# Masked attention, the circular attention, the combining of expert outputs and the token logits rewritten in one merged transformer kernel

## What was changed

Masked attention: keys and values are made within the sorting block of layer 1's experts, the values already multiplied by Wo (ctx @ (Wv Wo), with bv Wo + bo as one bias added to x). The queries are projected group by group inside the attention block. The mask goes into PSUM as a matmul of two rows ahead of the scores, the exponential is written straight into the block-diagonal tile, and the division by the sum is made when the result is added to x. Scores and maximum of group g+1 are issued before the output of group g. The mask is loaded to 2 partitions, not 128.

Circular attention: Wq is padded to 32 columns and four quarters of the tokens are projected into four groups of 32 PSUM partitions. The correlation matrix is made by 64 products over 32 partitions, without the trip of q and k through memory, and v by 64 products with the identity. The output rows of the 512 distinct (batch, channel) pairs are made once in y and spread over the tiles by 32 products with selector matrices.

Token logits: 8 products of 512 columns into quarters of PSUM and 8 transposes, instead of 32 products of 8 or 12 columns. Sorting: xn is stored with one partition's rows next to each other (the row lists are computed to match). Combine: the expert rows are read in the same order, each choice and each quarter into a buffer of its own; the first choice is scaled on ScalarE and added on GpSimd, the second on VectorE; after the last layer the output is stored quarter by quarter within the combine. In layer 1's attention (mLSTM) the gate preparation and the statistics of the output are put in another order.

```diff
+class ContextOfMasked:
...
+    def project_key(self, pe, c):
+        k, w = self.k, self.w
+        if c >= 2:
+            pe.wait_ge(self.k_out, c - 1)
+        k.nc.tensor.matmul(k.bank[2 + c % 2][:], w.w[:, 1, :], k.ctxT[:, c * CH:(c + 1) * CH], start=True, stop=True).then_inc(self.k_done, 1)
+    def tensor_first(self, pe):
+        k, w, nc = self.k, self.w, self.k.nc
+        pe.wait_ge(w.loaded, w.TOTAL)
+        nc.tensor.transpose(k.bank[6][:, 0:P], w.w[:, 2, :], k.ident[:]).then_inc(self.wv_turned, 1)
+        for c in range(self.EARLY):
+            self.project_key(pe, c)
+        pe.wait_ge(self.wv_copied, 1)
+        pe.wait_ge(self.bv_spread, 1)
+        nc.tensor.matmul(k.bank[6][:, P:2 * P], w.wv_turned[:], w.w[:, 3, :], start=True, stop=True)
+        nc.tensor.matmul(k.bank[6][:, 2 * P:3 * P], w.bv_rows[:], w.w[:, 3, :], start=True, stop=False)
+        nc.tensor.matmul(k.bank[6][:, 2 * P:3 * P], k.ones[0:1, :], w.bo[:], start=False, stop=True).then_inc(self.wvo_done, 1)
+    def tensor_middle(self, pe):
+        for c in range(self.EARLY, NC):
+            self.project_key(pe, c)
+        pe.wait_ge(self.wvo_copied, 1)
+    def tensor_values(self, pe, c):
+        k, w, nc = self.k, self.w, self.k.nc
+        if c >= 2:
+            pe.wait_ge(self.v_out, c - 1)
+        for t in range(TPC):
+            at = (c * TPC + t) * P
+            last = nc.tensor.matmul(k.bank[4 + c % 2][:, t * P:(t + 1) * P], k.ctxT[:, at:at + P], w.wvo[:], start=True, stop=True)
+        last.then_inc(self.v_done, 1)
+    def copy_key(self, act, c):
+        k, w = self.k, self.w
+        act.wait_ge(self.k_done, c + 1)
+        k.nc.scalar.activation(w.kT[:, c * CH:(c + 1) * CH], k.bank[2 + c % 2][:], ACT.Identity, bias=w.bcol[:, 1:2]).then_inc(self.k_out, 1)
...
@@ autocorrelation_attention
-                sp.wait_ge(ev, 2 * NC)
-                sp.dma_start(d_qk, qkT[:]).then_inc(tod, 16)
-                sp.wait_ge(tod, 16)
-                for d in range(DH):
-                    for i in range(2):
-                        sp.dma_start(rows[d::DH, i], d_qk[d, i].rearrange("(c b m) -> b c m", c=4, b=16)).then_inc(fromd, 16)
                 sp.wait_ge(gc, 2)
...
             @block.tensor
             def _(pe):
                 pe.wait_ge(wl, weights.TOTAL)
                 pe.wait_ge(k.ctx_loaded, 16)
-                for c in range(NC):
-                    for i, src in enumerate((k.xnT, k.ctxT)):
-                        n = 2 * c + i
-                        if n >= 4:
-                            pe.wait_ge(ev, n - 3)
-                        nc.tensor.matmul(k.bank[n % 4][0:DH, :], wq[:], src[:, c * CH:(c + 1) * CH],
-                                         start=True, stop=True).then_inc(pj, 1)
-                pe.wait_ge(fromd, 32 * DH)
-                for c in range(4):
-                    last = nc.tensor.matmul(k.bank[4][0:S, 0:S], rows[:, 1, c, :], rows[:, 0, c, :], start=c == 0, stop=c == 3)
+                for i, src in enumerate((k.xnT, k.ctxT)):
+                    for r in range(2):
+                        for c in range(4):
+                            at = c * ROW + r * HALF
+                            last = nc.tensor.matmul(k.bank[2 * i + r][c * W:(c + 1) * W, :], wq[:], src[:, at:at + HALF], start=True, stop=True)
+                        last.then_inc(pj, 1)
+                pe.wait_ge(ev_a, 2)
+                pe.wait_ge(ev_d, 2)
+                for n in range(BC):
+                    ns = slice(n * S, (n + 1) * S)
+                    for c in range(4):
+                        rows = slice(c * W, (c + 1) * W)
+                        nc.tensor.matmul(k.bank[4 + c][0:S, 0:S], qk[rows, 1, ns], qk[rows, 0, ns], start=n == 0, stop=n == BC - 1)
+                    for c in range(4):
+                        rows = slice(c * W, (c + 1) * W)
+                        last = nc.tensor.matmul(k.bank[c][0:S, n * DH:(n + 1) * DH], qk[rows, 1, ns], k.ident[rows, c * W:c * W + DH],
+                                                start=True, stop=True)
                 last.then_inc(gr, 1)
-                for c in range(4):
-                    last = nc.tensor.transpose(k.bank[5][0:S, c * P:(c + 1) * P], rows[:, 1, c, :], k.ident[:])
-                last.then_inc(vt, 1)
                 pe.wait_ge(sk, 32)
+                pe.wait_ge(gc, 2)
                 nc.tensor.matmul(k.bank[6][:, 0:S], k.ones[0:S, :], skew[:], start=True, stop=True).then_inc(co, 1)
                 pe.wait_ge(ci, 16)
                 for e in range(2):
                     last = nc.tensor.matmul(k.bank[7][0:S, e * D:(e + 1) * D], circ[:], wout[:, e, :], start=True, stop=True)
                 last.then_inc(wr, 1)
                 pe.wait_ge(wrc, 1)
-                pe.wait_ge(vxc, 2)
+                pe.wait_ge(vc, 1)
+                for t in range(2):
+                    for e in range(2):
+                        last = nc.tensor.matmul(k.bank[4][:, t * D:(t + 1) * D], v[:, t * 256 + e:(t + 1) * 256:2], wroll[:, e, :], start=e == 0, stop=e == 1)
+                last.then_inc(yd, 1)
+                pe.wait_ge(yc, 1)
+                pe.wait_ge(picked, 3)
                 for g in range(NC):
                     if g >= 4:
                         pe.wait_ge(xa, g - 3)
                     for i in range(TPC):
                         j = g * TPC + i
-                        for e in range(2):
-                            last = nc.tensor.matmul(k.bank[g % 4][:, i * D:(i + 1) * D], vx[:, e, j * P:(j + 1) * P], wroll[:, e, :], start=e == 0, stop=e == 1)
+                        last = nc.tensor.matmul(k.bank[g % 4][:, i * D:(i + 1) * D], pick[:, j % 16, :], y[:, j // 16, :], start=True, stop=True)
                     last.then_inc(om, 1)
...
@@ route
-                sp.dma_start(k.d_xn[0:T, :].rearrange("(j p) d -> p j d", p=P), k.xn[:]).then_inc(xst, 16)
+                sp.dma_start(k.d_xn[0:T, :].rearrange("(p j) d -> p j d", p=P), k.xn[:]).then_inc(xst, 16)
...
+                if beside is not None:
+                    beside.tensor_first(pe)
...
+                if beside is not None:
+                    beside.tensor_middle(pe)
...
+                    if beside is not None:
+                        beside.tensor_values(pe, g)
...
+def combine(k, m, out=None):
     nc, tag = k.nc, m.tag
...
+    PARTS, TP = 4, NT // 4
     with ExitStack() as st:
...
+        y = st.enter_context(nc.sbuf_tensor(f"{tag}_yback", [P, 2, PARTS, TP, D], F32))
+        back = [[k.sem(f"{tag}_y_back{c}{q}") for q in range(PARTS)] for c in range(m.choices)]
+        scaled, second, summed, stored = [k.sem(f"{tag}_{s}") for s in ("first_scaled", "second_added", "x_summed", "out_stored")]
+        rows = k.d_y[0:2 * T, :].rearrange("(p c j) d -> p c j d", c=2, j=NT)
+        def tiles(q):
+            return slice(q * TP, (q + 1) * TP)
         with nc.Block() as block:
...
             @block.sync
             def _(sp):
...
+                for q in range(PARTS):
+                    for c in reversed(range(m.choices)):
+                        sp.dma_start(y[:, c, q], rows[:, c, tiles(q), :]).then_inc(back[c][q], 16)
+                if out is not None:
+                    for q in range(PARTS):
+                        sp.wait_ge(summed, q + 1)
+                        sp.dma_start(out[:, tiles(q), :], k.x[:, tiles(q), :]).then_inc(stored, 16)
+                    sp.wait_ge(stored, 16 * PARTS)
             @block.scalar
             def _(act):
...
+                for q in range(PARTS):
+                    act.wait_ge(back[0][q], 16)
+                    for t in range(TP):
+                        j = q * TP + t
+                        last = nc.scalar.activation(y[:, 0, q, t, :], y[:, 0, q, t, :], ACT.Identity, scale=m.gate[:, 0, j:j + 1])
+                    last.then_inc(scaled, 1)
+            @block.gpsimd
+            def _(pool):
+                for q in range(PARTS):
+                    pool.wait_ge(scaled, q + 1)
+                    if m.choices == 2:
+                        pool.wait_ge(second, q + 1)
+                    xs = flat(k.x[:, tiles(q), :])
+                    nc.gpsimd.tensor_tensor(xs, flat(y[:, 0, q]), xs, ALU.add).then_inc(summed, 1)
             @block.vector
             def _(dve):
...
+                def add_second(q):
+                    dve.wait_ge(back[1][q], 16)
                     for t in range(TP):
                         j = q * TP + t
...
+                        last = nc.vector.scalar_tensor_tensor(out=k.x[:, j, :], in0=y[:, 1, q, t, :], scalar=m.gate[:, 1, j:j + 1],
+                                                              in1=k.x[:, j, :], op0=ALU.mult, op1=ALU.add)
+                    last.then_inc(second, 1)
+                def measure(q):
+                    dve.wait_ge(summed, q + 1)
+                    for t in range(TP):
+                        tile_stats(k, q * TP + t)
+                for q in range(PARTS):
+                    if m.choices == 2:
```

(156 more changed lines are left out.)

371 lines of the change are left out of this document (143 added, 228 removed).

## What the kernel has to compute

```python
# layer 0 attention: circular correlation of q and k over the 64 positions,
# meaned over batch and 8 channels, top 11 shifts, softmax, v rolled and summed
q = (Q @ Wq + bq).transpose(0, 2, 1)          # Wq is 128 x 8
k_ = (K @ Wq + bq).transpose(0, 2, 1); v = (V @ Wq + bq).transpose(0, 2, 1)
corr = jnp.real(jnp.fft.ifft(jnp.fft.fft(q) * jnp.conj(jnp.fft.fft(k_)))).mean(axis=(0, 1))
W_topk, I_topk = jax.lax.top_k(corr, 11); W_topk = jax.nn.softmax(W_topk)
# R3 = sum of w * roll(v, -shift); broadcast over 16 heads, reshaped to (B, L, 128)
return R @ Wout + bout
...
# layers 0, 1, 3 feed-forward: mixture of 8 experts of 512, each token to its
# best expert (layer 0) or its two best (layers 1 and 3), chosen by logits x @ Wr
...
# layer 2 attention, one head, 64 queries by 64 keys in each of 64 batches
Q = query @ Wq + bq; K = key_value @ Wk + bk; V = key_value @ Wv + bv
scores = jnp.einsum('bqh,bkh->bqk', Q, K) / jnp.sqrt(jnp.float32(hid))
scores = jnp.where(key_mask[:, None, :], scores, jnp.float32(-1000000000.0))
attn = jax.nn.softmax(scores, axis=-1)
return jnp.einsum('bqk,bkh->bqh', attn, V) @ Wo + bo
```

## The kernel as it stood

| what | value |
| --- | --- |
| time, median of 3 runs | 1677.79 us (1677.23 to 1685.66) |
| profiled execution, its time | 1678.51 us |
| profiled execution, its span | 1676.7 us |
| PE busy | 1179.5 us (70%) |
| DVE busy | 827.8 us (49%) |
| POOL busy | 811.4 us (48%) |
| ACT busy | 592.8 us (35%) |
| mean DMA rate | 58 GB/s |

### Profiler output for the unedited kernel

The page is one execution under the profiler, slowest core; times in us unless marked ns, Lnnn a source line. Parts: engine busy times, 40 slices in busy tenths (PEclk is TensorE's granted clock), DMA queues, the critical chain, the costliest instruction groups (busy, mean ns, idle before and its releaser), DMA issues. The chain is left out here.

```text
span 1676.7 us, 30164 instructions
## 1 busy us (share of the span) xinstructions
PE 1179.5 (70%) x8607; PEld 916.8 (55%) x8609; DVE 827.8 (49%) x2132; ACT 592.8 (35%) x1131; POOL 811.4 (48%) x924
## 2 busy tenths in 40 slices
PE   4284981699247888536477599983899978588880
PEld 1173871477246877515444356552578853487780
DVE  3144114555764333395588453323589952633334
ACT  3012550543204555332242122221445453255550
POOL 5112771656505777530054388883644410277770
PEclk9555996799657999868798699997899989699995
DMA  3105112500051111220030255553000001411115
GB/s 105 15 1 162 50 52 65 107 1 0 0 164 37 51 51 52 83 69 1 10 94 10 80 102 101 116 105 71 5 1 0 0 8 49 131 51 51 52 52 155
DMA packets 122773, 96.86 MB, mean 58 GB/s; under 512 B 24746, under 2 KB 105002, under 8 KB 122570
## 3 DMA queue, kind: packets, MB, share of 16 engines
q1 hardware_dynamic: 88802, 55.57, 12.2%
q0 software_dynamic: 23040, 33.06, 8.9%
q10 hardware_dynamic: 10864, 7.41, 1.5%
HBM read 66.37 MB, written 29.62 MB: 57 GB/s over the span
## 5 line engine op out<-in xcount | busy, mean ns | idle before, releaser
L849 PE MATMUL psum<-f_xsT,f_w1e 128*128 128x128 f32 x1472 | 212.0, 288 | 50.7 <-issue 29.1
L816 POOL DMA_INDIRECT f_xs<-d_xn,f_src x184 | 178.2, 969 | 139.1 <-SPq L812 84.0
L849 PEld LDWEIGHTS psum<-f_xsT,f_w1e 128*128 128x128 f32 x1472 | 183.7, 196 | 75.8 <-issue 45.7
L820 POOL DMA_INDIRECT d_y<-f_y,f_dst x184 | 181.4, 986 | 63.5 <-issue 52.8
L857 PE MATMUL psum<-f_w,f_hT 128*128 x1472 | 202.8, 281 | 0.0
L928 DVE TENSOR_TENSOR f_hpre<-psum,f_b 128x512 f32<-128x512 f32 x144 | 99.5, 691 | 190.9 <-PE psum L849 118.4
L857 PEld LDWEIGHTS psum<-f_w,f_hT 128*128 128x128 f32 x1472 | 178.2, 191 | 5.8 <-issue 0.2
L376 PE MATMUL psum<-ident,xn 128*128 128x128 f32 x256 | 48.1, 362 | 174.9 <-DVE xn L349 174.7
L883 ACT COPY f_w1e<-f_w 128x512 f32 x184 | 113.5, 617 | 91.7 <-PEq L1488 56.4
L376 PEld LDWEIGHTS psum<-ident,xn 128*128 128x128 f32 x256 | 40.2, 188 | 181.9 <-ACT xn L390 175.8
L898 ACT ACTIVATE f_hT<-f_hpre 128x512 f32<-128x512 f32 x144 | 90.7, 630 | 86.0 <-DVE f_hpre L928 82.6
(11 more groups left out here) (434 smaller groups left out, 2390.8 us busy)
## 6 DMA issues: line engine op xcount, KB each, us to landing
d_xn<-xn SPq DMA_DIRECT2D x3, 2048.0 KB, 9.5
f_yback<-d_y SPq DMA_DIRECT2D x10, 512.0 KB, 5.2
f_yback<-d_y ACTq DMA_DIRECT2D x10, 512.0 KB, 6.1
f_w<-in_L_ffn_W SPq DMA_DIRECT2D x2, 2048.0 KB, 15.4
a_v<-in_ctx SPq DMA_DIRECT2D x4, 1024.0 KB, 7.5
f_wg<-in_WgT SPq DMA_DIRECT2D x16, 256.0 KB, 2.8
f_wu<-in_WuT SPq DMA_DIRECT2D x16, 256.0 KB, 3.1
f_wd<-in_WdT SPq DMA_DIRECT2D x16, 256.0 KB, 4.1
```

Of the source, the lines that this page charges most:

```text
L816: nc.gpsimd.indirect_dma_start(xs[:, u % RX, :], None, k.d_xn, bass.IndirectOffsetOnAxis(m.src[:, n:n + 1], 0)).then_inc(gathered[u % RX], 16)
L820: nc.gpsimd.indirect_dma_start(k.d_y, bass.IndirectOffsetOnAxis(m.dst[:, n:n + 1], 0), y[:, u % RT, :], None).then_inc(scattered[u % RT], 16)
L849: last = nc.tensor.matmul(BH[u % 2][:, s * P:(s + 1) * P], w1e[:, u % RT, s * P:(s + 1) * P], xsT[:, u % 2, :], start=True, stop=True)
```

## Expected

Stages run one after another, so savings reach the end; masked attention, the largest term, was taken as bound by latency. The terms summed to minus 104 us, giving 1574 us, with 8 in 10 between 1550 and 1604.

## Measured

The kernel now needs 7.1% less time.

The changed kernel takes 1557.94 us (median of 10 runs, 1556.34 to 1562.5) against 1677.05 us before (also 10 runs, 1673.21 to 1685.66): a ratio of 0.9291, 95% interval 0.9274 to 0.9309. That is 119 us less; 104 were forecast, and 1557.94 lies inside the range of 1550 to 1604.

What follows compares the result with a forecast made beforehand.

Steps and rivals of the forecast that it cites:

- masked attention: Layer 2's attention: bound by latency, then VectorE sets about 7 us a group after an 8 us start; 35 us, minus 50.
- Circular attention: Layer 0's attention: minus 16 for the front part up to the correlation products and minus 14 for the final stretch.
- the combines: Adding expert rows back: longer runs in memory and half the additions moved; minus 6 in layer 1, 0 in layer 0, minus 6 in layer 3.
- the mLSTM reordering: Layer 1's attention, gate preparation and output statistics in another order: minus 2 us.
- the logits: Token logits in layers 0 and 1: 12.3 us each, quartered to 5 to 6; minus 13 us for both.
- the price in the sorting: Layer 1's sorting takes in keys and values, 15 us at full clock, up to twice that at half: plus 3 us.
- the price of the 128 small products and the projection: Circular attention's front part: no trip through memory, 128 small products replacing it and a quicker projection; minus 16 us.
- the trip: Circular attention's q and k through memory: TensorE waited 18.6 us for it; its loss is counted within the minus 16.
- The last stretch: End of circular attention: one product per tile instead of two half-height ones, TensorE and VectorE need some 15 us; minus 14.
- The slower end: Whole kernel: sorting held up 30 us, 0.4 us per gather and scatter, VectorE and GpSimd impeding each other; 1700 us, chance slower 0.02.

## Looking back

### Why the prediction was right, and where its terms were off

The direction and the time were right: 1574 us forecast, 1558 measured, because the gain was read stage by stage and the stages do add up. The largest part of the 119 us is masked attention: its stage became 51 us shorter, 45 us net of what that costs elsewhere. The measured time lies 16 us below the forecast and 8 above the lower end of the range. Circular attention (10 us), the combines (4.5), the mLSTM reordering (4) and the logits (2) all gave more than was said, and only the price in the sorting (4) went the other way.

**The main cause, masked attention, was forecast for the right reason and size.** It was said to be bound by latency, four groups going through the engines in turn, and to fall by 50 us. The stage fell from 98.1 to 47.0 us, and with the old stage and nothing beside the sorting the kernel takes 1603.09 us, 45 more than the changed one. The runs split the 51 us. With keys and values made in the stage again it is 19 us longer. With only VectorE's order put back it is 12.6 us longer. An estimate from that trace: about 10 of them are the serial order (its first cycle, at full clock, took 9.5 us, so three take 28.4, where the changed kernel's three took 18.2), and 2 to 3 are TensorE's clock, 0.85 instead of 0.97. About 19 us remain for the passes, the product and the mask work that left the block, and for effects between the parts; no run separated those. Some 15 of them lie in the group's cycle: its three repeats took 45.4 us before and 30.8 with only the order put back. Neither "overlap" nor "less work" alone is the explanation. The pace was named rightly as well: VectorE was to take about 7 us a group after a start of 8, and its first maximum came 7.3 us into the block, which then had 28.7 us for four groups.

**The price in the sorting was too small by half.** Keys and values there were to cost 3 us; they cost 7 (39.7 us against 32.8 from the row store to the end of the sorting), and with them taken out again the stretch with its experts was 6.5 us shorter. The work itself was rightly put at 15 us, up to twice that at half clock (TensorE was busy 18.5 us more there), but it was set against the stretch's idle time as a whole. TensorE takes its work in the order of its program: with 1.98 us of value products between two groups of one-hots (1.25 us), the cycle of a group went from 1.47 us to 2.85, which is TensorE's own work, and VectorE, with two buffers, waited 1.3 us each time. In the last groups, at full clock, the cycle was 2.0; with the products taken out it was 1.47 again. Moving three of the eight groups of value products ahead of the one-hots, where TensorE stands idle, should have won 4 us. The kernel then took 1557.66 us against 1557.94, and its sorting 38.7 us, within the 38.3 to 39.7 of the four traces that have this sorting unchanged. So the price is shown by the runs, and its reason by the traces, but the cure that this reason suggests did not show.

**Circular attention was forecast at minus 30 and gave 40.** The step that failed is the price of the 128 small products and the projection, minus 16 in sum. The products, issued in fours, took 5.1 us, and the front part fell by 23.9 us: the trip gave 17.6 (a wait of 18.6 us became one of 1.0), the projection 10.3 (13.9 us became 3.6), and the small products took 4.0 more than the 1.1 us of the correlation products before. The last stretch, put at minus 14, gave 15.2: it took 15.4 us, with VectorE busy 11.9 of them. Two things between them had been left out and nearly cancel: the output rows are made once, which costs 2.5 us, and the correlation leaves for memory 0.8 us after its products instead of 4.2, since VectorE no longer spreads v first. With the old circular attention the kernel takes 1596.57 us, 39 more.

**The combines were forecast at minus 12 and gave 16.5.** Layer 0 was put at zero and gave 3.0, layer 3 with its store gave 7.9 instead of 6. For layer 1 the minus 6 came (5.6), but one of its two reasons was a misreading. The 12 us for which VectorE stood waiting for rows were one wait, of which 6.8 lay before the combine began; behind the first load of 5.3 us the old combine never waited for rows. The new loading could and did take only 1.4 us off that load, and 4 us in all three combines; whether the longer runs in memory or the loads issued at once did it, no run shows. With VectorE doing all additions behind the same loads the kernel takes 1565.59 us: 7 us are due to the moved additions. The overlapped store gave 5.6 us: from the last addition to the end of the kernel 4.4 us are left, where there were 10.0. The moved additions gave 4.3 us in layer 1 and not their 8.7, for VectorE and GpSimd did impede each other: eight additions took 2.19 us alone, but 4.28, 3.00 and 2.99 beside GpSimd's adds of 2.35 us, 3.7 us more in all, and the longest single one took 2.43 us. The Trainium skill, in "SBUF — State Buffer", Who interferes with whom, says that a VectorE instruction with two SBUF inputs contends with a GpSimd instruction that reads SBUF, that one with at most one SBUF input does not (outside modes that use both ports), and that the ports the two engines share are locked by one at a time. The trace agrees: the statistics, which read one tile, took 1.63 us beside that add and 1.65 alone.

**The logits came as said** (minus 14.7 for both, 13 forecast). **The mLSTM reordering** was put at 2 us and gave 6.2, of which 0.6 before the first decay product and 5.6 from there to the end of the loop over the tiles, where a tile's sum of squares now stands ahead of the next tile's work. It was not run alone, so this cause is only argued.

**The slower end did not come.** The case for 1700 us needed 30 us in the sorting, 0.4 us for each of 184 gathers and 184 scatters, and VectorE and GpSimd in each other's way in the attention. Its sum does not come out: 27 us more in the sorting and 368 times 0.4 us give some 1750 us already, if none of them is hidden. The sorting cost 7, and layer 0's sorting and experts took 137.3 us against 137.2: the new row order shows no effect on the single rows that are gathered and scattered. In the attention block eight additions took 2.16 to 2.31 us; the two engines met in the combine instead.

### What to carry to other kernels

Read a stage as one chain: where no engine is busy for more than half of it, issuing the next group's first steps ahead of this group's last ones pays, and here TensorE's clock stayed up as well. Before you put a price on a wait, look at when it began: part of it may lie before the stage. Work can be hidden in another stage, but set it against the gap between two dependent steps and not against the stretch's idle total, since the engine takes its program in order and may stand there at half clock. When additions are split between VectorE and GpSimd on the same SBUF tiles, expect part of the gain to be lost.

### What was not expected of the hardware

- TensorE's clock is part of a reordering's price. With the same 244 matmul instructions in the attention block, the granted clock was 0.97 with the groups overlapped (25.58 us busy) and 0.85 with VectorE's order put back (30.44).
- The routing of layer 2's experts has the same instructions in all eight traces, and its length goes with the granted clock: 74.7 and 75.4 us at 0.95, 75.8 to 76.3 at 0.93, and 81.6 and 81.7 at 0.85. The spread of 7 us is as large as some of the effects measured here.
- Products of 32 rows and 64 or 8 columns, four side by side, came at 5.1 us for 128 of them, 0.04 us each, although they are float32.
- A scale on ScalarE from SBUF to SBUF (128x128, float32) took 388 ns, and 32 of them 10.1 us in layer 1. In layer 0, where each of 32 tiles is scaled there and then added on GpSimd, the two kept step: 9.45 and 9.40 us.
